# Bias, self term and state written into PSUM by ScalarE, and spectral mixing with the weights as the moving operand

## What was changed

In layer 0, ScalarE writes the convolution's bias into `cbank` and the first shifted term into `kbank`, where a matmul each did so (for each half-step two bf16 bias matmuls and one fp32 matmul go). It also writes the output's rectified value into the bank `turn`, on which TensorE then adds x, and copies the result to `x1_tile`, in place of VectorE's sum; and it copies `f` into the state's PSUM bank, from which VectorE now reads step 1 too. ScalarE's queue is reordered. In mixing, the weights are now the moving operand (128 columns) and the 16 columns of the spectrum the stationary one; the real and imaginary parts are added in PSUM, weight loads go one buffer ahead, and the results go to DRAM. Synthesis loads them from there already turned, so that its transposes and copies `picked` and `by_l` are gone.

```diff
+                        pool.wait_ge(S["coef_step"], j * COEF + 8)
                         old_sum(j - 1, o, 4)
...
                 def products(j, p, k):
 
                     done, c = products_done[p], co[p]
+                    h = h_bank[p]
                     if k == 1:
-                        h = f[p]
-                        dve.wait_ge(S["f_ready"], j + 1)
+                        dve.wait_ge(S["state_ready"], j + 1)
...
-                def last(j, p):
-
-                    if p == 0:
-                        dve.wait_ge(S["x1_stored"], pair_of(j) * 16)
-                    dve.wait_ge(out_ready[p], pair_of(j) * 2 + 2)
-                    dve.wait_ge(S["x_turned"], j + 1)
-                    tt(x1_tile[:, :, UR * p:UR * (p + 1)], out_turned[:], turn[:].rearrange("c (h r) w -> c h r w", h=2),
-                       ALU.add, S["x1_added"])
...
                 def f_copy(j, q):
                     if not (isinstance(j, int) and j < 2):
-                        act.wait_ge(products_done[q], product_count(j - 2, 1))
                         act.wait_ge(S["start_ready"], j - 1)
+                        act.wait_ge(S["state_ready"], j - 1)
                     act.wait_ge(S["norm_step"], norm_count(j, 2))
                     nc.scalar.copy(f[q][:], s6[:, 1 + UR * q:1 + UR * (q + 1)]).then_inc(S["f_ready"], 1)
+
+                def state_copy(j, q):
+                    act.wait_ge(S["f_ready"], j + 1)
+                    if not (isinstance(j, int) and j < 2):
+                        act.wait_ge(products_done[q], product_count(j - 2, STEPS))
+                    nc.scalar.copy(h_bank[q][:], f[q][:]).then_inc(S["state_ready"], 1)
...
+                def bias_seed(j, h):
+
+                    act.wait_ge(S["cbank_open"], 1)
+                    act.wait_ge(S["relu_done"], j * 2 + h)
+                    nc.scalar.copy(cbank[:], conv_bias[:, h]).then_inc(S["bias_set"], 1)
+
+                def self_seed(j, q):
+
+                    act.wait_ge(S["pads_ab"], j * 2 + 2)
+                    act.wait_ge(S["shifted_ready"], j * 2)
+                    nc.scalar.copy(kbank[:], ab[:, 1, UR * q:UR * (q + 1), 0:NLON]).then_inc(S["self_seeded"], 1)
+
+                def x1_copy(j, p):
+                    if p == 0:
+                        act.wait_ge(S["x1_stored"], pair_of(j) * 16)
+                        act.wait_ge(S["x1_stats"], pair_of(j) * 2)
+                    act.wait_ge(S["x_turned"], j + 1)
+                    nc.scalar.copy(x1_tile[:, :, UR * p:UR * (p + 1)], turn[:].rearrange("c (h r) w -> c h r w", h=2)).then_inc(S["x1_added"], 1)
...
                 def output(j, p):
                     act.wait_ge(accumulated[p], pair_of(j) * STEPS + STEPS)
-                    act.wait_ge(S["x1_added"], j)
+                    act.wait_ge(S["convin_ready"], j * 2 + 8)
                     for h in range(2):
-                        nc.scalar.activation(out_turned[:, h], sum_bank[p][:, h], ACT.Relu, scale=out_affine[:, 0, h:h + 1],
+                        nc.scalar.activation(turn[:, UR * h:UR * (h + 1)], sum_bank[p][:, h], ACT.Relu, scale=out_affine[:, 0, h:h + 1],
                                              bias=out_affine[:, 1, h:h + 1]).then_inc(out_ready[p], 1)
 
                 def half(j, p, group, previous=True):
 
                     o = 1 - p
                     evacuate(j, p, 1)
-                    f_copy(j + 2, p)
+                    if p == 0:
+                        f_copy(j + 2, p)
                     reciprocal(j + 1)
                     mask_of(j + 2, p, group)
                     convin_copy(j + 2, p, 0)
...
                     evacuate(j, p, 2)
                     old_coefficient(j + 1, o)
                     relu(j + 2, p, 0)
+                    bias_seed(j + 2, 1)
                     if previous:
                         output(j - 1, o)
                     square(j + 2, p, 0)
                     v_of(j + 2, p)
                     shifted(j + 1, o, 0)
+                    if previous:
+                        x1_copy(j - 1, o)
+                    state_copy(j + 1, o)
+                    if p == 0:
+                        block_rows(j + 3, o)
                     evacuate(j, p, 3)
                     shifted(j + 1, o, 1)
+                    if p == 0:
+                        f_copy(j + 3, o)
                     relu(j + 2, p, 1)
+                    bias_seed(j + 3, 0)
+                    square(j + 2, p, 1)
+                    if p == 1:
+                        block_rows(j + 3, o)
                     pads_ab(j + 2, p)
-                    square(j + 2, p, 1)
-                    block_rows(j + 3, o)
+                    self_seed(j + 2, p)
...
-                        mm = nc.tensor.transpose(turn[:, g], blocks4[:, 4 * h + g].rearrange("p r c -> p (r c)"), mat("eye"))
+                        mm = nc.tensor.matmul(turn[:, g], blocks4[:, 4 * h + g].rearrange("p r c -> p (r c)"), mat("eye"),
+                                              is_transpose=True, start=(g == 0), stop=True, skip_group_check=True)
...
                 def conv(j, h, blocks=range(NB_ // 2)):
                     if 0 in blocks:
                         pe.wait_ge(S["convin_ready"], j * 2 + h + 1)
-                        pe.wait_ge(S["relu_done"], j * 2 + h)
-                        nc.tensor.matmul(cbank[:].rearrange("p k r c -> p (k r c)"), row_pick[:],
-                                         conv_bias[:, h].rearrange("p k r c -> p (k r c)"), start=True, stop=False, skip_group_check=True)
+                        pe.wait_ge(S["bias_set"], j * 2 + h + 1)
...
+                def self_term(j, q, parts=range(3), seeded=True):
 
                     a, b = ab[:, 0, UR * q:UR * (q + 1)], ab[:, 1, UR * q:UR * (q + 1)]
                     if 0 in parts:
                         pe.wait_ge(S["pads_ab"], j * 2 + 2)
                         pe.wait_ge(S["relu_done"], j * 2 + 2)
-                        pe.wait_ge(S["shifted_ready"], j * 2)
-                        nc.tensor.matmul(kbank[:], mat("prev_minus_next"), a[:, :, inner], start=True, stop=False)
+                        if seeded:
+                            pe.wait_ge(S["self_seeded"], j)
+                        nc.tensor.matmul(kbank[:], mat("prev_minus_next"), a[:, :, inner], start=not seeded, stop=False, skip_group_check=True)
                     if 1 in parts:
-                        nc.tensor.matmul(kbank[:], mat("minus_eye"), b[:, :, 2:NLON + 2], start=False, stop=False)
-                    if 2 in parts:
-                        nc.tensor.matmul(kbank[:], mat("eye"), b[:, :, 0:NLON], start=False, stop=True).then_inc(S["self_done"], 1)
+                        mm = nc.tensor.matmul(kbank[:], mat("minus_eye"), b[:, :, 2:NLON + 2], start=False, stop=seeded, skip_group_check=True)
+                        if not seeded:
+                            mm = nc.tensor.matmul(kbank[:], mat("eye"), b[:, :, 0:NLON], start=False, stop=True, skip_group_check=True)
+                        mm.then_inc(S["self_done"], 1)
...
                 def turn_x(j, p):
                     pe.wait_ge(S["x2_loaded"], pair_of(j) * 16 + 16)
-                    pe.wait_ge(S["convin_ready"], j * 2 + 8)
+                    pe.wait_ge(out_ready[p], pair_of(j) * 2 + 2)
                     for h in range(2):
                         for r in range(UR):
-                            mm = nc.tensor.transpose(turn[:, UR * h + r], x2[:, UR * p + r, h * HALF:(h + 1) * HALF], mat("eye"))
+                            mm = nc.tensor.matmul(turn[:, UR * h + r], x2[:, UR * p + r, h * HALF:(h + 1) * HALF], mat("eye"),
+                                                  is_transpose=True, start=False, stop=True, skip_group_check=True)
...
+                straight = [sb(f"straight{i}", [P, MODES, 2, B]) for i in range(2)]
+                crossed = [sb(f"crossed{i}", [P, MODES, 2, B]) for i in range(2)]
+                mix_out = sb("mix_out", [P, 4, P])
...
-                    with sp.Fori(0, LOADS // 2) as t:
+                    for i in range(2):
+                        sp.dma_start(wl[i][:], w_rows[:, :, i * LL:(i + 1) * LL, :]).then_inc(w_loaded[i], 16)
+                    with sp.Fori(0, LOADS // 2 - 1) as t:
                         for i in range(2):
-                            sp.wait_ge(mixed, t * (2 * LL))
-                            sp.dma_start(wl[i][:], w_rows[:, :, bass.ds((t * 2 + i) * LL, LL), :]).then_inc(w_loaded[i], 16)
+                            sp.wait_ge(mixed, (t * 2 + i + 1) * (LL * 2))
+                            sp.dma_start(wl[i][:], w_rows[:, :, bass.ds((t * 2 + 2 + i) * LL, LL), :]).then_inc(w_loaded[i], 16)
...
-                                pe.wait_ge(mixed_out, (t * 2 + i) * (OUT_STEPS * LL))
-                                for m in range(MODES):
-                                    part = spec[:, bass.ds((t * 2 + i) * LL + l, 1), m, :, :].rearrange("p a s b -> p (a s b)")
```

(113 more changed lines are left out.)

121 lines of the change are left out of this document (58 added, 63 removed).

## The computation

```
x = x + L0(group_norm(x))        # x: (8, 128, 128, 256), float32
x = x + L1(group_norm(x))

L0(s0): h = fsrc = h0 = s0
  g, g1 = relu(bn(dwconv3x3(h, wg))), relu(bn(dwconv3x3(h, wg1)))
  gy, gx = sobel(h);  Dx = 1/(gy*gy/4 + 1);  Dy = 1/(gx*gx/4 + 1)
  ux = .5*(roll(g,1,2) - roll(g,-1,2)); vy = .5*(roll(g1,1,3) - roll(g1,-1,3))
  A, B, E, D, c0, cm, cp = per-element coefficients of those
  for _ in range(5):
      prev = h
      h = D*(c0*h0 - 2*E*h + cm_x*roll(h,1,2) + cp_x*roll(h,-1,2)
                           + cm_y*roll(h,1,3) + cp_y*roll(h,-1,3)) + D*(2*DT)*fsrc
      h0 = prev
  return relu(bn(h))

L1(x): xf = rfft(x) ; x_spec = einsum('lmt,bctm->bclm', pct*w, xf)
  out = einsum('bilm,iolm->bolm', x_spec[:, :, :32, :32], weights)   # complex, "mixing"
  return irfft(einsum('lmt,bclm->bctm', pct, out))
```

## Baseline

| what | number |
|---|---|
| time, median of 3 (lowest, highest) | 18335.2 us (18333.4, 18339.71) |
| the profiled execution: its own time, its span | 18334.8 us, 18333.0 us |
| busy: PE, PEld, DVE, ACT, POOL | 17371.5, 14584.1, 15211.7, 7425.5, 6747.1 us |
| mean granted TensorE clock | 0.948 |
| 16400 to 16700 us (mixing): PE busy, granted clock, DMA share, GB/s | 222.71 us, 0.50, 0.40, 109 |
| 17500 to 18333 us (synthesis): PE busy, granted clock, DMA share, GB/s | 708.96 us, 0.89, 0.71, 264 |
| layer 0, a conv bias matmul starts (every second one) | 8001.41, 8030.17, 8058.83 us |
| loads of `wl`, 8192 KB each: number, median from issue to landing | 16, 54.6 us |
| DVE `x_tile` sum of layer 0, mean of one | 675 ns |
| DVE `prod_c` of 128x1020, read from `f` and read from `h_bank`, mean | 1447 ns, 1209 ns |
| 17330 to 18330 us: ACT `by_l` copies, busy and idle before; ACT `picked` copies, busy | 59.1 us, 19.7 us (x112); 26.9 us (x14) |

### Profiler output for the unedited kernel

The page is one execution under the profiler, slowest core; times in us unless marked ns, Lnnn a source line. Parts: engine busy times, 40 slices in busy tenths (PEclk is TensorE's granted clock), DMA queues, the critical chain, the costliest instruction groups (busy, mean ns, idle before and its releaser), DMA issues. The chain is left out here.

```text
span 18333.0 us, 364741 instructions
## 1 busy us (share of the span) xinstructions
PE 17371.5 (95%) x123282; PEld 14584.1 (80%) x123282; DVE 15211.7 (83%) x19973; ACT 7425.5 (41%) x13775; POOL 6747.1 (37%) x3601
## 2 busy tenths in 40 slices
PE   6799999999999999999999999999999999977788
PEld 5688888888888888888888888888888886577766
DVE  7799999999999999999999999999999995100133
ACT  0344444444444444444444444444444442100143
POOL 0344444444444444444444444444444442000011
PEclk9899999999999999999999999999999998855688
DMA  9000000000000000000000000000000003533467
GB/s 294 33 32 32 32 32 32 32 32 32 32 32 32 32 32 32 32 32 32 32 32 32 32 32 32 32 32 32 32 32 32 32 32 114 194 110 110 145 243 272
DMA packets 894536, 1149.57 MB, mean 63 GB/s; under 512 B 38000, under 2 KB 762992, under 8 KB 894192
## 3 DMA queue, kind: packets, MB, share of 16 engines
q1 hardware_dynamic: 857648, 1015.01, 16.7%
q0 software_dynamic: 36864, 134.23, 1.8%
HBM read 880.66 MB, written 268.44 MB: 63 GB/s over the span
## 5 line engine op out<-in xcount | busy, mean ns | idle before, releaser
L493 POOL TENSOR_TENSOR prod_old<-prod_old,co_src 128x512 f32<-128x512 f32 x1537 | 2173.3, 1414 | 3597.7 <-DVE minus_dab L582 2303.2
L886 PE MATMUL cbank<-conv_w,convin 128*128 128x128 f32 x24720 | 3093.7, 275 | 0.0
L886 PEld LDWEIGHTS cbank<-conv_w,convin 128*128 128x128 f32 x24720 | 3003.5, 192 | 39.0 <-issue 1.0
L924 PE MATMUL sum_bank<-mats,prod_c 128*128 128x128 f32 x20504 | 2686.3, 274 | 119.1 <-DVE prod_c L579 119.1
L924 PE MATMUL sum_bank<-mats,prod_w 128*128 128x128 f32 x20504 | 2686.2, 274 | 17.4
L579 DVE TENSOR_TENSOR prod_c<-co_cross,h_bank 128x1020 f32<-128x1020 f32 (+1 forms) x4100 | 2626.0, 681 | 0.0
L804 ACT COPY h_turned<-sum_bank 128x512 f32<-128x512 f32 x2051 | 1200.8, 585 | 3351.1 <-PE sum_bank L924 3351.1
L924 PEld LDWEIGHTS sum_bank<-mats,prod_c 128*128 128x128 f32 x20504 | 2296.5, 141 | 240.0 <-DVE prod_c L579 240.0
L579 DVE TENSOR_TENSOR prod_w<-co_cross,h_bank 128x1024 f32<-128x1024 f32 x2050 | 2483.8, 1212 | 0.0
L924 PEld LDWEIGHTS sum_bank<-mats,prod_w 128*128 128x128 f32 x20504 | 2296.0, 141 | 138.0 <-DVE prod_w L579 137.9
L493 POOL TENSOR_TENSOR s<-x,norm_scale 128x1536 f32<-128x1536 f32 x258 | 889.9, 3449 | 2438.5 <-ACT f L737 1884.2
(11 more groups left out here) (160 smaller groups left out, 29708.3 us busy)
## 6 DMA issues: line engine op xcount, KB each, us to landing
x<-in_x SPq DMA_DIRECT2D x515, 512.0 KB, 4.0
stat_rows<-in_x SPq DMA_DIRECT2D x256, 512.0 KB, 4.9
x_scratch<-x_tile SPq DMA_DIRECT2D x256, 512.0 KB, 2.6
an_rows<-x_scratch SPq DMA_DIRECT2D x256, 512.0 KB, 4.7
wl<-in_L_conv_weights SPq DMA_DIRECT2D x16, 8192.0 KB, 54.6
sy_rows<-x_scratch SPq DMA_DIRECT2D x256, 512.0 KB, 6.1
y<-sy_out POOLq DMA_DIRECT2D x256, 512.0 KB, 6.9
x<-in_x SPq DMA_DIRECT2D x518, 128.0 KB, 3.7
```

Of the source, the lines that this page charges most:

```text
L493: nc.gpsimd.tensor_tensor(out, a, b, op).then_inc(done, 1)
L886: mm = nc.tensor.matmul(cbank[:, :, :, g4 * CB:(g4 + 1) * CB], convin[:, g, dx:dx + P], conv_w[:, g, dx], start=False, stop=(g4 == NB_ // ...
L924: mm = nc.tensor.matmul(bank[:, h, r], tile[:, r, h * HALF:(h + 1) * HALF], mat(through), is_transpose=True, start=(start and h == 0 and r ...
```

## Expected

The prediction took TensorE to bound layer 0, about 80% of the time. Gains of 435 us there, 450 in mixing and 80 in synthesis sum to 965 us, so 17370 us, range 17050 to 17720 us.

## On the chip

The kernel now needs 5.3% less time.

| | time, median (range) |
|---|---|
| before | 18334.3 us (18325.05 to 18339.71, 4 runs) |
| after | 17355.8 us (17353.5 to 17362.4, 4 runs) |
| ratio | 0.9467, 95% interval 0.9451 to 0.9484 |

The change makes the kernel 978 us faster. The two traces tell where: the first load of mixing's weights was issued at 16071.2 us and now at 15676.6 us, 395 us earlier, nearly all of which is layer 0's (its last step's sum started at 15332.4 us and now at 14929.7 us, 403 us earlier); mixing, from that issue to its last matmul, took 1208 us and now takes 703 us (to 16379.8), 505 us less; synthesis took 1054 us and now takes 981 us, 73 us less.

What follows compares the result with a forecast made beforehand.

Steps and rivals of the forecast that it cites:

- 435 us for layer 0: Layer 0: a net gain of 0.85 us in each of 513 half-steps, 435 us in all.
- 450 for mixing: Mixing, about 1210 us before: 450 us gained, with the clock's rise to 2.4 GHz weighed at 60%.
- 80 for synthesis: Synthesis: transposes and copies go, 120 us in all on ScalarE, partly hidden by the stores of y; 80 us gained.
- The step that failed: Layer 0: TensorE, 99% busy, binds; its stream loses 1.30 us a half-step, and VectorE falls from 27.8 to 26.9 us.
- The wait for the rectified output: Layer 0: adding x must now wait for the rectified sum, some 0.4 us a half-step.
- The net gain: Layer 0: 0.85 us a half-step, after new waits are set against the 1.30 us of removed matmuls.
- The forecast's rival: Layer 0: ScalarE's longer queue adds over 3 us of waits a half-step, about 18900 us at 3; chance of slower 0.05.
- early loads: Mixing: loading weights one buffer ahead hides most of the 319 us wait, leaving 900 us at 1.2 GHz.
- the higher clock: Mixing: the wide moving operand may raise the granted clock from 1.2 to 2.4 GHz, weighed at 60%.
- the claim that at 2.4 GHz the loads bind: Mixing: at 2.4 GHz weight transfers set the time; eight pairs of loads, an estimated 70 us each, make 560 to 620 us.
- its two cases: Mixing: 900 us if the clock stays at 1.2 GHz, 560 to 620 us at 2.4 GHz, the latter weighed at 60%.

## Looking back

### Why the prediction was right in its sum, and where it was not

**The sum and its stages.** The forecast was 17370 us, from 435 us for layer 0, 450 for mixing and 80 for synthesis; measured were 17355.8 us, from 395, 505 and 73. The total held, and each stage came near its figure. The reason given for layer 0 did not hold, and in layer 0 and mixing part of the agreement is luck. By size mixing was furthest off; by cause layer 0 was.

**Layer 0: main cause missed.** The step that failed said that TensorE binds, that a half-step (the work on two image rows) falls with the 1.30 us of three matmuls that leave its stream, and that VectorE, going only from 27.8 to 26.9 us, "no longer limits much". The runs showed another cause. ScalarE's copy of `f`, the normalized rows that a unit (two image rows) starts from, was moved earlier in its queue for every second unit, which the forecast did not price at all. In the kernel before, GpSimd's scaling of six rows (3.45 us) waited for that copy and then ran over VectorE's `tnewton`, an operation that reads two tiles of SBUF:

```profile
8049.29 0.62 ACT L737 COPY f<-s 128x512 f32<-128x512 f32 x1
...
8050.35 3.45 POOL L493 TENSOR_TENSOR s<-x,norm_scale 128x1536 f32<-128x1536 f32 x1 [7.29 <-ACT f L737]
...
8051.59 2.77 DVE L582 SCALAR_TENSOR_TENSOR tnewton<-pm,rcp 128x512 f32<-128x512 f32 x1
```

That is the kernel before, and this the same place in the kernel after, where the scaling starts right behind `pm`, runs beside the products that read the state from PSUM, and is nearly done when `tnewton` comes:

```profile
8014.51 3.46 POOL L480 TENSOR_TENSOR s<-x,norm_scale 128x1536 f32<-128x1536 f32 x1 [4.92 <-DVE pm L570]
...
8015.00 1.21 DVE L567 TENSOR_TENSOR prod_w<-co_cross,h_bank 128x1024 f32<-128x1024 f32 x1
...
8017.51 1.00 DVE L570 SCALAR_TENSOR_TENSOR tnewton<-pm,rcp 128x512 f32<-128x512 f32 x1
```

With that copy alone put back, the kernel took 17804 us, 449 us more, and a half-step took 28.8 us as before the change. So the move of the copy is what opened layer 0's gain of about 400 us: without it the three matmuls, and the work taken from VectorE, saved nothing there that can be seen. The move alone, in the kernel before, was not run. There, in the stretch from 8001 to 8059 us, TensorE waited for VectorE only behind the long `tnewton`, which comes in every second half-step, and the half-step without it took 28.0 us instead of the mean of 28.71:

```profile
8017.99 0.60 PE L924 MATMUL sum_bank<-mats,co_start 128*128 128x128 f32 x4
...
8045.99 0.60 PE L924 MATMUL sum_bank<-mats,co_start 128*128 128x128 f32 x4
```

So I estimate that the move alone would have given about 0.7 of the 0.80 us a half-step that layer 0 gained. The table shown before the forecast had no row of `tnewton`; its mean of 1720 ns beside 692 ns for `pm`, an operation of the same kind and size, was the sign to look for.

The Trainium skill, "SBUF — State Buffer", section "SBUF: two separate sides", says that VectorE and GpSimd share a pair of ports under an exclusive lock, which a GpSimd operation holds to its end, and which a VectorE operation with two SBUF inputs needs. By that rule `tnewton` must wait and a product that reads the state from PSUM must not. The trace agrees: `tnewton` took 2.77 us under GpSimd's operation and 0.68 us when clear of it, while `prod_w` from `h_bank` took 1.21 us under it, which is its mean.

**What sets the half-step now.** It is a loop-carried chain, that is, one that goes from engine to engine and comes back to its start one half-step later. These are its turning points in the kernel after:

```profile
8016.27 0.60 PE L945 MATMUL sum_bank<-mats,prod_old 128*128 128x128 f32 x4
...
8025.87 1.28 DVE L567 TENSOR_TENSOR prod_c<-co_cross,h_bank 128x1020 f32<-128x1020 f32 x2
...
8044.23 0.60 PE L945 MATMUL sum_bank<-mats,prod_old 128*128 128x128 f32 x4
```

TensorE turns step 4's old term (8016.27). With that its tile is free, and VectorE writes the next old term's product, makes `tnewton`, `rcp`, step 2's products and four coefficients, then step 5's first product (8025.87). TensorE sums step 5 (8027.21), waits for the output, adds x and runs on to the next old term (8044.23, a period of 27.96 us). VectorE's part is 10.94 us, TensorE's 17.02 us. Its parts were told apart by runs. One of the removed matmuls put back, where it stands beside VectorE's part, cost only 0.17 us of its 0.86 us. The wait for the output, in TensorE's part, cost all of its 0.48 us: moving the transposes of x behind the next convolution blocks gave 277 us, 0.54 us a half-step. A VectorE product of 0.68 us outside the chain cost nothing. ScalarE's square moved ahead of the bias writing, which brings `pm` 0.44 us sooner, gave 24 us and no more. That this chain is complete was not tried further: the turned old term as its entry is read from traces, not isolated by a run, and of the three removed matmuls only the fp32 one was put back.

**Layer 0: what held.** The wait for the rectified output was forecast as 0.4 us and measured 0.48. The net gain was forecast as 0.85 us a half-step and was 0.80. The agreement is partly luck. The forecast took 1.30 us of matmuls off and put some 0.45 us of waits on, as if TensorE had waited for nothing before; its 28.6 us (the starts give 28.71) counted waits as work. But TensorE lost 0.7 us a half-step to waits before and loses 1.16 after (0.48 for the output, 0.68 for VectorE). The waits did grow by some 0.45 us, but as 0.7 that went with the long `tnewton` and 1.16 that came. The forecast's rival, over 3 us of waits from ScalarE's longer queue, did not come.

**Mixing.** The direction held, and so did the two reasons, early loads and the higher clock. Early weight loads alone, in the kernel before, gave 252 us, with the clock still at 0.50. The rest of the change to mixing then brought the clock to 1.00 and 253 us more. Mis-sized was the claim that at 2.4 GHz the loads bind, at 560 to 620 us: mixing took 703 us, with TensorE busy from the landing of the first load to the end. The term that was off is the matmul: about 0.22 us was implied (the 0.43 us that the forecast estimated at 1.2 GHz, halved), and it measured 0.43 us on its own, 0.325 us on average with the overlap where one quarter of the bank (32 of its 128 partitions) gives way to the next. With the moving operand contiguous instead of 512 bytes apart a matmul took 0.22 us and mixing 620 us; with the quarters taken in turn, 607 us. Then the loads do bind, as forecast. The forecast's 450 us stood between its two cases, some 600 us gained at 2.4 GHz and some 300 at 1.2; 703 us fits neither case, so that 505 lies near 450 is luck too. And of the 319 us that it counted as waiting for weights, 305 were that and 14 a wait for VectorE.

The Trainium skill, "SBUF — State Buffer", section "Door 1: The DMA port swizzle", says that SBUF is read in 16-byte lines and that each access to a new line pays a penalty. The trace agrees for this operand: with each number in a line of its own a matmul took twice as long, 0.43 against 0.22 us.

**Synthesis.** Forecast were 80 us of the 120 that ScalarE's copies took; 73 came. Of the 47 us between, 11 lie at its start, where TensorE waited 18.6 us for the results to come back from DRAM; before, it waited 7.4 us there for a constant. That the stores of y hide the rest was only argued, and the cause stays open.

### What to carry to other kernels

Where two engines are both over 95% busy, look for the loop-carried chain before pricing work by either engine's total: here a matmul beside the other engine's part of the chain cost 0.17 of its 0.86 us, and a wait in TensorE's own part cost its full length. Compare an operation's mean with others of its size; a mean of more than twice the usual was here the sign that another engine held it up, and moving what triggers that engine was worth more than removing work. When a matmul's operands are swapped, see how the new moving operand lies in memory, and where each matmul writes only a part of one quarter of the bank's partitions, let neighbours write different quarters.

### What the hardware showed

- Mixing's granted clock was 0.50 with the 16-column moving operand, both where TensorE had gaps (busy 888 of 1166 us) and where early loads had closed them (busy 883 of 910 us), and 1.00 with the 128-column operand (busy 650 of 650 us). With contiguous columns or the quarters in turn, where TensorE waits for weights, it was 0.83 and 0.70 on average; the loads set the time there.
- At granted clocks of 1.00 and 0.83 on average, 128 columns of four-byte numbers took TensorE 0.43 us a matmul when they lay 512 bytes apart, and 0.22 us when they lay side by side.
- Matmuls onto different quarters of a bank's partitions overlapped fourfold: at the same 393 ns an instruction, 3940 instructions kept TensorE busy 220 of 560 us with the quarters in turn, and 4013 kept it busy 650 of 650 us with four pairs on one quarter.
- A VectorE operation on two SBUF tiles took 2.77 us under GpSimd's 3.45 us, and counts as busy in all of it, so that VectorE's 97% before held some 0.87 us of waiting in each half-step of 28.71 us.
